# FFN gate and value products split apart around other TensorE work, with weight splitting and the layernorm inverse moved

## What was changed

Four things are done together. In the loop, `ffn_up` becomes two functions: the gate products are issued before `value_projection` (the V product of the attention) and the value products after the next step's q product. The FFN weights are no longer split in the prologue: the raw weights are fetched at each layer's border, ScalarE copies the high part and GpSimd subtracts the low part, once for each layer; the prologue keeps 18 pieces. The inverse standard deviation of the global layernorms is made on ScalarE as exp(-0.5 ln(var + eps)). In the global attention the first two score tiles of a sequence are issued ahead of its value products, and both projections of the next sequence ahead of the last tile's attention product (into banks 0 to 3, not 2 to 5).

```diff
-PIECES = len(SECTIONS) // 2 + 1
+PIECES = len(SECTIONS) // 2
@@ GpSimd
-            def global_inverse(n):
-                pool.wait_ge(s["gmv_ready"], n + 1)
-                pool.tensor_tensor(vare[:, :], mv[:, :, 1], eps_row[:, :], ALU.add).then_inc(s["gve_step"], 1)
-                pool.wait_ge(s["gve_step"], n + 1)
-                pool.tensor_tensor(rstd[:, :], vare[:, :], minus_half[:, :], ALU.pow).then_inc(s["grstd_ready"], 1)
...
-            for n, pieces in ((1, 4), (2, 4), (3, 4), (4, 4), (5, 4), (6, 4)):
+            for n, pieces in ((1, 2), (2, 3), (3, 3), (4, 3), (5, 3), (6, 4)):
                 if n > 1:
-                    global_inverse(n)
                     pool.wait_ge(s["gxn_ready"], n + 1)
...
+            def ffn_weights_low(layer):
+                if layer is None:
+                    return
+                pool.wait_ge(s["wff_hi"], layer + 1)
+                pool.tensor_tensor(wff[:, 1, :], wff_raw[:, :], wff[:, 0, :].bitcast(F32), ALU.subtract).then_inc(s["wff_ready"], 1)
...
             for step in range(STEPS + 3 * UNROLL):
+                ffn_weights_low(entered_at(step, 16))
@@ ScalarE
+            def global_inverse(n):
+                act.wait_ge(s["gmv_ready"], n + 1)
+                act.activation(vare[:, :], mv[:, :, 1], ACT.Ln, bias=eps_row[:, 0:1]).then_inc(s["gve_step"], 1)
+                act.wait_ge(s["gve_step"], n + 1)
+                act.activation(rstd[:, :], vare[:, :], ACT.Exp, scale=-0.5).then_inc(s["grstd_ready"], 1)
...
+                    if i == 0 and b:
+                        global_inverse(NORM_AT[b - 1, 1])
+                    if i == 4 and b + 1 < B:
+                        global_inverse(NORM_AT[b + 1, 0])
...
-                act.wait_ge(s["f_y"], layer * BLOCKS)
-                act.dma_start(wff[:, :, :].bitcast(F32).rearrange("p h n -> p (h n)"), wsplit[layer - 1, PIECES - 1]).then_inc(s["wff_in"], 16)
+                act.wait_ge(s["wff_ready"], layer)
+                act.dma_start(wff_raw[:, :], Wff[layer]).then_inc(s["wff_in"], 16)
+
+            def ffn_weights_high(layer):
+                if layer is None:
+                    return
+                act.wait_ge(s["wff_in"], 16 * layer + 16)
+                need(act, "f_y", layer * BLOCKS)
+                act.activation(wff[:, 0, :], wff_raw[:, :], ACT.Copy).then_inc(s["wff_hi"], 1)
...
-                ffn_renewed(renewed_at(step, 14))
+                ffn_renewed(renewed_at(step, 0))
+                ffn_weights_high(entered_at(step, 14))
@@ TensorE, global attention
-            project_values(0)
             for b in range(B):
                 scores_global(b, 0)
                 scores_global(b, 1)
+                project_values(b)
                 turn_global(b, 0)
...
                     if i == 7 and b + 1 < B:
                         project_global(b + 1, 0)
+                        project_global(b + 1, 1)
                     attend_global(b, i)
...
-                if b + 1 < B:
-                    project_global(b + 1, 1)
-                    project_values(b + 1)
@@ TensorE, local loop
-            def ffn_up(b, step):
+            def ffn_gate_products(b, step):
...
-                need(pe, "wff_in", layer * 16)
+                pe.wait_ge(s["wff_ready"], layer + 1)
...
                     mm.then_inc(s["f_gate"], 1)
+
+            def ffn_values(b):
+                if b is None:
+                    return
                 for ch in range(CH):
                     w = CW[ch]
                     pe.wait_ge(s["f_gel"], b * CH + ch + 1)
...
             for step in range(STEPS + 3 * UNROLL):
                 projection(step, 0)
+                ffn_values(block_at(step, 2))
                 turn_probabilities(step - 6, (block_at(step, 1), "f_xnT", lambda b: b + 1), (block_at(step, 2), "f_u", lambda b: b * CH + 1),
...
                 ffn_down(block_at(step, 3), step)
+                ffn_gate_products(block_at(step, 1), step)
                 value_projection(step - 3)
-                ffn_up(block_at(step, 1), step)
```

More of the change, by code:

```diff
@@ L68, in renewed_at, with entered_at @@
     return layer if (step - place) % UNITS == 0 and 0 < layer < DEPTH else None
+def entered_at(step, place):
+    layer = (step - place) // UNITS
+    return layer if (step - place) % UNITS == 0 and 0 <= layer < DEPTH else None
 def last_block_at(step, place):
@@ L99, in build @@
         mask = sb("mask", [P, 2, 2, KEYS], BF16)
-        minus_half = sb("minus_half", [P, TPB])
         keep = sb("keep", [P, 2])
@@ L128, in build @@
         wff = sb("wff", [P, 2, FFW], F32R)
+        wff_raw = sb("wff_raw", [P, FFW])
         w2 = wff[:, :, 2 * DFF:FFW].rearrange("p h (k n) -> p h k n", n=D)
@@ L175, in build @@
             qk_gain = early.enter_context(nc.sbuf_tensor("qk_gain", [P, DEPTH, 2 * 2 * DH], F32))
-            wraw = early.enter_context(nc.sbuf_tensor("wraw", [P, 2, FFW], F32))
+            wraw = early.enter_context(nc.sbuf_tensor("wraw", [P, 2, 2, 512], F32))
             rstage = shared("rstage", [P, 2, TPB, 2 * 2 * DH])
-            wstage = early.enter_context(nc.sbuf_tensor("wstage", [P, 2, 2 * FFW], F32R))
+            wstage = early.enter_context(nc.sbuf_tensor("wstage", [P, 2, 2, 2, 512], F32R))
         vtok = sb("vtok", [P, 2, UPT, OCT * DH])
@@ L188, in build @@
         probT = sb("probT", [P, PAIRS, P])
-        wsplit = nc.dram_tensor("wsplit", (DEPTH - 1, PIECES, P, 2 * FFW), F32, kind="Internal").ap()
+        wsplit = nc.dram_tensor("wsplit", (DEPTH - 1, len(SECTIONS), P, 2 * 512), F32, kind="Internal").ap()
         rsplit = nc.dram_tensor("rsplit", (DEPTH - 1, P, TPB * 2 * 2 * DH), F32, kind="Internal").ap()
@@ L203, in build @@
             gs_ready gm_step gm_ready ge_ready gt_ready gte_a gte_d go_ready gri_step gx_ready gout_ready
-            overlays_set wo_in wff_in
+            overlays_set wo_in wff_in wff_hi wff_ready
             sqq_ready sqk_ready ssq_ready ssk_ready sg_ready ln_ready rn_ready rotq_ready rotk_ready add_ready qkr_ready trq_ready trk_ready seed_ready bits_set
@@ L237, in raw_fetched @@
                 layer, k = j // PIECES, j % PIECES
[L238 to L241, removed]
+                sp.dma_start(wraw[:, j % 2, :, :].rearrange("p s n -> p (s n)"), Wqkv[layer][:, k * 1024:(k + 1) * 1024]).then_inc(wraw_in[j % 2], 16)
             def split_stored(j):
                 layer, k = j // PIECES, j % PIECES
-                width = 2 * FFW if k == PIECES - 1 else 4 * 512
-                sp.dma_start(wsplit[layer - 1, k][:, 0:width], wstage[:, j % 2, 0:width].bitcast(F32)).then_inc(w_stored[j % 2], 16)
+                sp.dma_start(wsplit[layer - 1, 2 * k:2 * k + 2].rearrange("s p n -> p s n"),
+                             wstage[:, j % 2, :, :, :].bitcast(F32).rearrange("p s h n -> p s (h n)")).then_inc(w_stored[j % 2], 16)
             raw_fetched(0)
@@ L250, in _ @@
             sp.dma_start(wo[:, :, :].rearrange("p k n -> p (k n)"), Wo[0]).then_inc(s["wo_in"], 16)
+            sp.dma_start(wff_raw[:, :], Wff[0]).then_inc(s["wff_in"], 16)
             for layer in range(1, DEPTH):
@@ L269, in section_renewed @@
                 sp.wait_ge(s[("projq_ready", "projk_ready", "vp_ready")[w]], layer * UNITS - 1 + oc)
-                sp.dma_start(wparts[:, k, :, :].bitcast(F32).rearrange("p h n -> p (h n)"), wsplit[layer - 1, k // 2][:, k % 2 * 1024:k % 2 * 1024 + 1024]).then_inc(wparts_in[k], 16)
+                sp.dma_start(wparts[:, k, :, :].bitcast(F32).rearrange("p h n -> p (h n)"), wsplit[layer - 1, k]).then_inc(wparts_in[k], 16)
             def rotation_renewed(layer, half):
@@ L358, in _ @@
             pool.tensor_copy(ident_bf[:, :], ident[:, :]).then_inc(s["id_ready"], 1)
-            pool.memset(minus_half[:, :], -0.5).then_inc(s["ones_ready"], 1)
             pool.memset(xs_in[:, 0:B * PITCH:PITCH], 0.0)
@@ L364, in _ @@
             pool.memset(ssq[:, :, 1], 1e-24)
-            pool.memset(eps_row[:, :], LNEPS)
+            pool.memset(eps_row[:, :], LNEPS).then_inc(s["ones_ready"], 1)
             pool.memset(mask[:, :, :, :], 0.0).then_inc(s["mask_ready"], 1)
@@ L378, in _ @@
             pool.memset(mask[0:2 * WIN, 0, 0, 0:WIN], NEG).then_inc(s["mask_ready"], 1)
-            pool.wait_ge(s["ones_ready"], 1)
-            def global_inverse(n):
-                pool.wait_ge(s["gmv_ready"], n + 1)
-                pool.tensor_tensor(vare[:, :], mv[:, :, 1], eps_row[:, :], ALU.add).then_inc(s["gve_step"], 1)
-                pool.wait_ge(s["gve_step"], n + 1)
-                pool.tensor_tensor(rstd[:, :], vare[:, :], minus_half[:, :], ALU.pow).then_inc(s["grstd_ready"], 1)
             def rotary_gains(layer):
@@ L403, in weights_split @@
                     pool.wait_ge(w_stored[slot], 16 * ((j - PIECES) // 2))
[L404 to L412, removed]
+                parts = wstage[:, slot, :, :, :] if layer else wparts[:, 2 * k:2 * k + 2, :, :]
```

(40 more changed lines are left out.)

## What the kernel has to compute

```
mod = (silu(c) @ wmod).reshape(4, 6, 1, 128); sa, ca, ga, sb, cb, gb = mod
ga, gb = sign(g) * maximum(abs(g), 0.25)
h = layernorm(x) * (1 + ca) + sa
x = x + ga * softmax((h Wq + bq) (h Wk + bk)^T / sqrt(128)) (h Wv + bv)   # 1,024 x 1,024 scores
h = layernorm(x) * (1 + cb) + sb
y = h
for i in range(6):
    # windowed attention: 16 heads of 64, window 32 and the one before it
    q, k, v = split(shift(y) @ Wqkv[i]); q, k = rotary(l2norm(q) * qs), rotary(l2norm(k) * ks)
    y = local_softmax(8 q k^T) v @ Wo[i] + y
    # feed-forward, DIM_INNER = 341
    n = layernorm(shift(y)) * g + bln
    a, gate = split(n @ W1[i] + b1, 2)
    y = (a * gelu(gate)) @ W2[i] + b2 + y
x = x + gb * y
```

## Baseline

| | |
|---|---|
| time, median of 3 runs (lowest, highest) | 3241.17 us (3239.01, 3252.73) |
| profiled execution | 3247.59 us, its span 3245.8 us |
| TensorE (PE) busy | 3132.2 us, 97% |
| VectorE (DVE) busy | 2712.8 us, 84% |
| ScalarE (ACT) busy | 2522.3 us, 78% |
| GpSimd (POOL) busy | 2442.1 us, 75% |

### One profiled run, no edit

One profiled execution on the slowest core, in us unless ns is written; L12 is line 12 of the kernel. 1 busy time (PEld: TensorE's weight loads), 2 busy tenths in 40 slices (PEclk: granted clock), 3 DMA queues, 4 the chain that ended last, 5 costly groups with the idle time before them and its releaser, 6 DMA issues. The chain is left out here.

```text
span 3245.8 us, 151130 instructions
## 1 busy us (share of the span) xinstructions
PE 3132.2 (97%) x63141; PEld 2614.1 (81%) x63141; DVE 2712.8 (84%) x6367; ACT 2522.3 (78%) x5220; POOL 2442.1 (75%) x1536
## 2 busy tenths in 40 slices
PE   7869999999999999999999999999999999999996
PEld 6757888888888888888888888888888888888885
DVE  6559888888888888888888888888888888888883
ACT  3337888887888888888888888888888888788884
POOL 6458787787777777777777778777777777777773
PEclk9889999999999999999999999999999999999998
DMA  4551111132111122211122211122111122121111
GB/s 168 195 189 47 45 44 46 46 88 72 50 43 45 50 81 63 63 42 47 50 81 63 63 45 44 47 79 70 57 50 44 45 79 72 56 57 45 47 54 29
DMA packets 109237, 211.00 MB, mean 65 GB/s; under 512 B 19344, under 2 KB 40080, under 8 KB 104592
## 3 DMA queue, kind: packets, MB, share of 16 engines
q1 hardware_dynamic: 106544, 193.36, 20.2%
q10 hardware_dynamic: 2016, 7.98, 0.7%
HBM read 46.91 MB, written 28.53 MB: 23 GB/s over the span
## 5 line engine op out<-in xcount | busy, mean ns | idle before, releaser
L456 POOL TENSOR_TENSOR qks<-work 128x1024 f32<-128x1024 f32 x384 | 910.2, 2370 | 524.9 <-DVE work L1216 508.1
L843 PE MATMUL psum<-wparts,xhi 128*128 128x512 f32 x2304 | 788.6, 423 | 14.9 <-POOL xlo L442 8.0
L464 POOL TENSOR_TENSOR qkr<-qks,rnorm 128x1024 f32<-128x1024 f32 x384 | 731.5, 1905 | 0.4
L605 ACT ACTIVATE sq<-psum 128x512 f32<-128x512 f32 x768 | 455.3, 593 | 117.8 <-PE psum L843 90.0
L1214 DVE TENSOR_TENSOR work<-psum,rot 128x512 f32<-128x512 f32 x768 | 523.6, 682 | 6.1 <-ACT sq L605 3.7
L1187 DVE TENSOR_REDUCE ssq<-sq 128x8 f32<-128x512 f32 x768 | 475.9, 657 | 0.0
L843 PE MATMUL psum<-wparts,xlo 128*128 128x512 f32 x1152 | 454.5, 395 | 0.0
L927 PEld LDWEIGHTS psum<-probT,vsh 64*64 64x64 f32 x12288 | 326.2, 134 | 140.6 <-issue 140.2
L843 PEld LDWEIGHTS psum<-wparts,xhi 128*128 128x128 f32 x2304 | 380.1, 191 | 60.7 <-issue 7.7
L868 PE MATMUL psum<-kT,qTs 64*32 64x64 f32 x24576 | 421.5, 218 | 0.0
L868 PEld LDWEIGHTS psum<-kT,qTs 64*32 64x32 f32 x24576 | 359.6, 107 | 64.7 <-issue 64.0
(11 more groups left out here) (151 smaller groups left out, 6137.5 us busy)
## 6 DMA issues: line engine op xcount, KB each, us to landing
vsh<-vtok SPq DMA_DIRECT2D x384, 192.0 KB, 2.4
vsh<-vtok SPq DMA_DIRECT2D x384, 64.0 KB, 2.7
wsplit<-wstage SPq DMA_DIRECT2D x15, 1024.0 KB, 6.4
wparts<-wsplit SPq DMA_DIRECT2D x30, 512.0 KB, 4.1
xsh<-xs_in SPq DMA_DIRECT2D x192, 64.0 KB, 2.4
ff_x<-x_mid SPq DMA_DIRECT2D x96, 128.0 KB, 2.4
wraw<-Wqkv_dram SPq DMA_DIRECT2D x18, 512.0 KB, 4.1
wsplit<-wstage SPq DMA_DIRECT2D x5, 1066.0 KB, 8.1
```

Of the source, the lines that this page charges most:

```text
L456: pool.tensor_tensor(qks[:, :, :], rcos, rsin, ALU.add).then_inc(s["add_ready"], 1)
L464: pool.tensor_tensor(qkr[:, n % 2, :, :], qks[:, :, :], rnorm[:, :].unsqueeze(2).to_broadcast([P, 2 * OCT, DH]), ALU.mult).then_inc(s["qkr ...
L605: act.activation(sq[:, w * OCT:(w + 1) * OCT, :], bank[w].rearrange("p (h n) -> p h n", n=DH), ACT.Square).then_inc(s[("sqq_ready", "sqk_r ...
L843: mm = pe.matmul(out, xparts[xp][:, ti, :], wparts[:, SECTION_AT[w, oc], wp_, :], start=(k == 0), stop=(k == 2))
```

## A guess before measuring

TensorE was taken to bound the local loop. Gains of 30 (FFN gap), 14 (inverse) and 5 us (new order), less 3 us of delay, made 46 us off 3241: 3195 us predicted, between 3175 and 3218.

## Timing with the edit

Faster: a run takes 1.7% less time than it did.

The kernel takes 3191.62 us (median of 4 runs, 3188.01 to 3193.73) against 3244.29 us for the kernel before in the same comparison: ratio 0.9827, 95% interval 0.9815 to 0.9839, 52.7 us less. It lies within 4 us of the forecast of 3195 us.

The account below looks back on a forecast made before the run.

Parts of the forecast that it names:

- The FFN gap: Local loop: TensorE's value products wait for the gelu, 0.7 us for each of 48 blocks, 34 us; 30 us counted as gain.
- 3 us for the borders of the layers: Layer borders: six low parts on GpSimd, about 2.1 us each, and six ScalarE copies, 1 us each, cost 3 us of delay.
- The row of waits: Profile row for the loop from 300 us: value products wait for the gelu, 24.4 us over 46 of 48 blocks.
- the statement that the V product and the next q product together fill the gap: FFN in the loop: three matmuls each, about 1.4 us, fill the gelu wait while the values start no earlier.
- the two stalls behind GpSimd's power: Prologue: TensorE stands 8 us twice, 16.3 us, behind the layernorm inverse in GpSimd's stream; moving it to ScalarE gains 14 us.
- the new order of scores and values: Global attention: value products after the scores partly fill the exponential waits at sequence starts, 14.2 us in four; gain 5 us.
- The way to a slower time: Later values hold bank 4, probability transposes wait 1 us per block, border splits stall, prologue gain lost: 3260 us; slower 0.02.

## Review

### Why the prediction was right, and where its steps were not

The time came out 4 us from the forecast of 3195 us, but two terms of the sum were wrong in size, and one step was wrong in kind. That it came so near is in part luck: the sum had 46 us of gain, where 52.7 us were measured, but the kernel before ran at 3244.3 us in the comparison and not at the 3241 us from which the sum started, and a prologue counted much too low stood beside a loop counted a little too high.

**The gain in two parts.** The main cause of the 52.7 us is that TensorE no longer stands idle behind two other engines' in-order streams, GpSimd's in the prologue and ScalarE's in the loop. The larger part is the prologue, where the local loop starts 35.6 us earlier (198.4 us, before 234.0; one profile is good to some 3 us): the inverse alone, moved from GpSimd to ScalarE, gave 23.1 us there, 18.7 us in the medians of the time, and the last 12.5 us came with 18 weight splits on GpSimd in place of 24. In the loop the next q product now fills the wait for the gelu: an FFN block takes 61.00 us and not 61.57 us, 24.0 us over the loop. With gates and values put back together, and all else as in the change, the kernel took 3215.0 us, 23.4 us more than 3191.6.

**The FFN gap: nearly right in size, wrong in how it is filled.** I put the gap between gates and values at 0.7 us a block from the starts of the matmuls and the gain at 30 us less 3 us for the borders of the layers. The block gained 0.57 us and the loop 24.0 us. The row of waits had 24.4 us in all, and that was nearer. The step that failed is the statement that the V product and the next q product together fill the gap. With only the V product between gates and values the kernel took 3217.8 us, no better than the 3215.0 us with none; with only the q product it took 3182.5 us, 0.9797 of the kernel before (0.9781 to 0.9814), where the full change has 0.9827. The gelu comes 3.2 us after the k transposes in both orders, because ScalarE works through copies and a table load of 1.28 us ahead of it, without a pause for the last 3.57 us, and the V product was issued inside this stretch already. Only work from behind the gap fills it. The V product's move costs 0.17 us a block: the gates then come before GpSimd's low part of their input is ready and before the banks they need are read.

**The prologue: right mechanism, half the size.** I counted 14 us for the two stalls behind GpSimd's power and 5 us for the new order of scores and values, 19 us; it gave 35.6 us. The inverse alone gave 23.1 us, more than the 16.3 us of both stalls: with them the stretches at 1.2 GHz in and after the stalls shrink as well. With the inverse alone the prologue's wait for the normalized rows was 11.7 us shorter, and TensorE was busy for 6.8 us less. Over the whole change the mean granted clock of the prologue went from 0.91 to 0.99, and the same 1,133 matmuls were busy for 13.1 us less. How much of this lay on the path was not separated. The new order alone started the loop 12.2 us earlier and took 7.6 us off the median; on top of the inverse it gave nothing (210.9 us with and without it). So the 5 us for it were too little or too much, by what else is changed.

**What I did not see: VectorE and GpSimd get in each other's way.** I took the six splits fewer in the prologue for neutral and counted only their cost at the layer borders. With the inverse and the new order but all 24 splits, the loop started at 210.9 us; the lighter GpSimd stream, 18 splits in turns of two to four, brought the last 12.5 us. With 24 splits a 0.34 us normalization on VectorE lasts up to 2.51 us while a GpSimd split of 2.35 us runs, and three normalizations lose 11.4 us; after the change they lose 2.0 us. TensorE's wait for the normalized rows goes from 8.1 to 0.8 us with it; that the rest of the 12.5 us follows from this too, through the clock, is likely but was not shown. The kernel before did not show this: its power stood between the splits and the normalization in one stream, so the two never ran together, and all its normalizations took 2.13 or 2.14 us apart from the last (2.40 us). The Trainium skill, "SBUF — State Buffer", section "Who interferes with whom", says that VectorE and GpSimd share a pair of ports, that `tensor_scalar` can hold it in some of its modes, and that whichever issues first keeps it for the whole instruction while the other fully blocks. The trace agrees: each long normalization is about as long as the GpSimd instruction beside it (2.51 and 2.35 us, 2.23 and 2.07 us).

**The borders: no larger than forecast.** I counted 3 us for the splits of the FFN weights that now stand at the borders. The copy of the FFN weights took 1.10 us on ScalarE and the low part 2.46 us on GpSimd, six times each, and the trace shows no engine waiting for either. The blocks at the borders take 61.33 us and not 61.00 us, about 1.7 us in all.

**The way to a slower time did not come about.** I had feared that the later value products make the next products on TensorE wait for VectorE, 1 us in each block. The transposes of the probabilities, right behind the values, wait for VectorE only twice in the whole loop, 0.9 us each.

Still open is how the 12.5 us divide between the number of the splits and their new turns, and what the new order is worth beside 18 splits. No run separated these.

### What to carry to other kernels

To fill a wait, find what the awaited result hangs on (here ScalarE's own stream, not the gate products), and bring in work from behind the wait; work that already stands between that point and the wait only changes places with its neighbours. When a small step is moved off a shared in-order stream, look at what its place had kept apart: here the inverse on GpSimd was slow, but it kept weight splits from running beside the normalizations. The parts of a change can be worth 23.1 and 12.2 us alone and 23.1 us together, so each is best measured on top of the others too. And an anchor read from one profile has its own spread (some 3 us in this prologue), so it is read beside the medians.

### What the runs showed of the hardware

- A `tensor_scalar` of 128x128 float32 on VectorE takes 0.34 us, and up to 2.51 us when a GpSimd instruction runs beside it; the row's mean hides this, the longest of its durations shows it.
- A table load on ScalarE took 1.28 us here, and from the end of the copy ahead of it to the gelu behind it it is 1.31 us (1024.15 to 1025.46). The Trainium skill, "ScalarE: Activation LUTs", section "What ACT_TABLE_LOAD costs", gives about 1.28 us for the load itself, and 2.66 us for every switch with a drain of about 1.38 us. The trace agrees with the first figure and shows no room for the drain; for the whole switch the measurement decides.
- With the gelu wait present or gone, TensorE is busy for 3132.2 us and 3118.0 us: its busy share (97% and 98%) says little of what a wait is worth. The distance from block to block says it to 0.1 us: four kernels with the old order in the loop have 61.57 or 61.58 us.
- In the prologue the same 1,133 matmuls were busy for 181.5 us at a mean granted clock of 0.91 and for 168.4 us at 0.99.
